# Two graph attention layers on one core: earlier loads, a second buffer of split words, and work moved between VectorE, ScalarE and GpSimd

## What was changed

The two halves of x are loaded on ScalarE's queue, and the adjacency loads of the second supertile are issued between the split products of layer 0 instead of behind them. The split words have two buffers, taken in turn; the second lies in memory that is free at the time. ScalarE compares one step ahead of the copy of split words in the first supertile, and copies the turned and projected groups of layer 0 but the last. In layer 0 the values s are summed in three parts over two supertiles, the mean of x is taken in four passes of one matmul, and two looks a supertile (three in the last but one) are taken there; layer 1 has three a supertile from its second on. Between the layers VectorE runs the epilogue itself and GpSimd the split products of groups 5 to 7; GpSimd sums the values group by group. At the end a new `finish` adds the two sides of each tile as it is summed, with ScalarE's scaling, and the wait for the last store stands behind the load of the flag.

```diff
-LOOK = (1, 2, 4, 5)
-LATE = NU * (NQ - 2)
-LATER_LOOK, LAST_LOOK = 5, 2
+LOOKS = {2: (5, 6), NQ - 2: (4, 5, 6)}
+LATE_LOOKS = {1: (2, 4, 6), NQ - 1: (1, 2, 3)}
+LATE = 11
 WEIGH = 2
-SUMS = 5
+MEAN_STEPS = (1, 2, 4, 5)
...
-        top = split[:, :, :, :, :, :].rearrange("p n b s r c -> p (n b s r c)").bitcast(BF16)\
-            .rearrange("p (n b s r c h) -> p n b s r c h", n=1, b=NB, s=2, r=2, h=2)[:, :, :, :, :, :, 1]
-        half_sums = enc[:, 0, :, :].rearrange("p t j -> p (t j)").rearrange("p (c f) -> p c f", f=F)
+        lots = NB * 2 * 2 * FD
+        other_split = [flat[:, 0:lots].rearrange("p (b s r c) -> p b s r c", b=NB, s=2, r=2) for flat in (
+            mask_t[:, NQ - 3].rearrange("p k t i -> p (k t i)").bitcast(F32),
+            enc[:, 1:3].rearrange("p u t j -> p (u t j)"))]
+        def parts_of(layer, g):
+            return split[:, :, :, :, :] if g % 2 == 0 else other_split[layer]
+        def top_of(layer, g):
+            return parts_of(layer, g).rearrange("p b s r c -> p (b s r c)").bitcast(BF16)\
+                .rearrange("p (b s r c h) -> p b s r c h", b=NB, s=2, r=2, h=2)[:, :, :, :, :, 1]
...
+        def s_lots(layer, q):
+            return 6 if layer else 2 if q < 2 else 4
...
+                eng.wait_ge(turned, KB * (NQ - 1) + 6 if g % 2 else 1)
+            if n > 1:
+                eng.wait_ge(w_vec, WEIGH * (n - 1))
+                eng.wait_ge(w_act, n - 1)
+            ops.tensor_tensor(parts_of(layer, g)[:, :, :, 0, :], val[:, cs, :].unsqueeze(2).broadcast_to([P, NB, 2, FD]),
                               bcol[:, :, cs].rearrange("p s b -> p b s").unsqueeze(3).broadcast_to([P, NB, 2, FD]),
-                              ALU.mult).then_inc(w_prod, 1)
+                              ALU.mult).then_inc(w_prod[g % 2], 1)
...
-            sp.dma_start(x_chunks[:, half:].rearrange("p (k b) d -> p k (b d)", b=NB), x_v[1])\
-                .then_inc(x_landed[1], 16)
...
             all_supertiles(sp, body)
-            store(1, NQ - 1)
-            sp.wait_ge(stored, 16 * 2 * NQ)
+            sp.wait_ge(out_end, 1)
+            sp.dma_start(out_v[NQ - 1], xout[:, :, :].rearrange("p t d -> p (t d)")).then_inc(stored, 16)
...
             for g in range(KB):
                 multiply(pool, nc.gpsimd, 0, g)
+                if g % KP == 1:
+                    load_adj(1, g // KP)
             def body(layer, q):
                 done = before(layer, q)
                 stages = {0: epilogue_sums, 1: epilogue_empty_rows, 2: epilogue_divide, 4: epilogue_norm,
                           5: epilogue_end}
-                loads = {0: (0,), 2: (1,), 4: (2,), 6: (3,)} if layer == 0 and not is_last(q) else {}
+                loads = {0: (0,), 2: (1,), 4: (2,), 6: (3,)} if layer == 0 and not (is_first(q) or is_last(q)) else {}
...
-            def sum_values():
...
+                    if layer == 0 and k == 3 and q >= 2:
+                        add_values(q - 2)
+            def change_layers():
+                multiply(pool, nc.gpsimd, 1, 5)
+                add_values(NQ - 2)
+                multiply(pool, nc.gpsimd, 1, 6)
+                pool.wait_ge(pdone[0], EPI[0] * NQ - 3)
+                nc.gpsimd.tensor_tensor(rstd, var, mhalf, ALU.pow).then_inc(pdone[0], 1)
+                multiply(pool, nc.gpsimd, 1, 7)
+                add_values(NQ - 1)
+            def add_values(g):
+                pool.wait_ge(grp_set, 3 * g + 1)
+                v = val[:, NB * g:NB * g + NB, 0:F]
+                if g == 0:
+                    nc.gpsimd.tensor_tensor(vsum[:, :, :], v[:, 0:2], v[:, 2:4], ALU.add).then_inc(val_summed, 1)
+                else:
+                    for h in range(2):
+                        pool.wait_ge(val_summed, 2 * g - 1 + h)
+                        nc.gpsimd.tensor_tensor(vsum[:, :, :], vsum[:, :, :], v[:, 2 * h:2 * h + 2], ALU.add)\
+                            .then_inc(val_summed, 1)
             for layer in range(2):
                 for q in range(NQ):
-                    body(layer, q)
                     if layer == 1 and is_first(q):
-                        sum_values()
-            pool.wait_ge(pdone[1], EPI[1] * NQ - 3)
-            nc.gpsimd.tensor_tensor(rstd, var, mhalf, ALU.pow).then_inc(pdone[1], 1)
+                        change_layers()
+                    else:
+                        body(layer, q)
+            pool.wait_ge(var_end, 1)
+            nc.gpsimd.tensor_tensor(rstd, var, mhalf, ALU.pow).then_inc(rstd_end, 1)
...
-            act.dma_start(x_chunks[:, 0:half].rearrange("p (k b) d -> p k (b d)", b=NB), x_v[0])\
-                .then_inc(x_landed[0], 16)
+            for h in range(2):
+                act.dma_start(x_chunks[:, h * half:(h + 1) * half].rearrange("p (k b) d -> p k (b d)", b=NB), x_v[h])\
+                    .then_inc(x_landed[h], 16)
...
+                nc.scalar.copy(w, top_of(layer, g).rearrange("p b s r c -> p b s (r c)")).then_inc(w_act, 1)
+            def copy_turned(g):
+                act.wait_ge(rows_turned, g + 1)
+                if later(g):
+                    act.wait_ge(projected, g)
+                apart(act, g)
+                nc.scalar.copy(xt[:, :, :], pg[:, 0:TI * F].rearrange("p (h i) -> p h i", i=P)).then_inc(xt_set, 1)
...
+                nc.scalar.copy(vv[:, g, :, 0:F], v[:, :, 0:F]).then_inc(grp_set, 1)
+                nc.scalar.copy(dd[:, g, :], v[:, :, F]).then_inc(grp_set, 1)
+                nc.scalar.copy(scol[:, 1, g, :], v[:, :, F + 1]).then_inc(grp_set, 1)
...
-                        keep_parts(0, k)
-                        if k == 3:
-                            exps_of_s(0)
+                        else:
+                            keep_parts(0, k - 1)
+                        if k == KB - 1:
+                            keep_parts(0, k)
+                        if k == 6:
+                            exps_of_s(0, 0, 2)
+                    if layer == 0 and is_second(q) and k == KB - 1:
+                        exps_of_s(0, 2, NQ)
                     if layer == 0 and is_last(q):
                         if k == 2:
...
                         if k >= 5:
                             keep_parts(1, k - 5)
                     if layer == 1 and is_first(q):
-                        if k == 2:
+                        if k == 1:
                             exps_of_d(1, NB * EARLY, NB * (EARLY + 1), 2)
-                        if k in (0, 1, 3, 4, 7):
-                            keep_parts(1, {0: 3, 1: 4, 3: 5, 4: 6, 7: 7}[k])
+                        if k in (0, 1, 4, 5, 7):
+                            keep_parts(1, {0: 3, 1: 4, 4: 5, 5: 6, 7: 7}[k])
                     if layer == 1 and is_second(q) and k == 1:
-                        exps_of_s(1)
+                        exps_of_s(1, 0, NQ)
+                    if layer == 0 and done is not None and k == 0 and not is_second(q):
+                        group_values(q - 2)
+                    if layer == 0 and done is not None and k == KB - 1 and not is_last(q):
+                        copy_turned(done[1])
                     if done is not None and done[0] == 1 and k == 5:
                         elu(done[1])
             all_supertiles(act, body)
...
-            elu(NQ - 1)
+            act.wait_ge(pdone[1], EPI[1] * (NQ - 1))
+            for t in range(TI):
+                act.wait_ge(tile_summed, t + 1)
+                nc.scalar.activation(num[:, t, :], part[:, t, 0, :], ACT.Copy, scale=acol[:, 1, 0, NQ - 1, t:t + 1])\
+                    .then_inc(side_scaled, 1)
+            act.wait_ge(low_end, 1)
+            nc.scalar.activation(tmp[:, :, 0:F], tmp[:, :, 0:F], ACT.Exp).then_inc(elu_exp, 1)
...
+            def sum_s(q0, q1, products, sums):
+                dve.wait_ge(s_first, products)
+                nc.vector.tensor_reduce(scol[:, 0, q0:q1, :].rearrange("p q t -> p (q t)"), s_prod[:, TI * q0:TI * q1],
+                                        AX.X, ALU.add).then_inc(s_set, 1)
+                dve.wait_ge(s_set, sums)
...
-                dve.wait_ge(w_prod, n + 1)
-                nc.vector.tensor_tensor(rest, split[:, 0, :, :, 0, :], top[:, 0, :, :, 0, :], ALU.subtract)\
+                dve.wait_ge(w_prod[g % 2], n // 2 + 1)
+                nc.vector.tensor_tensor(rest, both[:, :, :, 0, :], top[:, :, :, 0, :], ALU.subtract)\
                     .then_inc(w_vec, 1)
                 dve.wait_ge(w_vec, WEIGH * n + 1)
-                nc.vector.tensor_tensor(w[:, :, :, 2, :], rest, top[:, 0, :, :, 1, :], ALU.subtract)\
+                nc.vector.tensor_tensor(w[:, :, :, 2, :], rest, top[:, :, :, 1, :], ALU.subtract)\
...
-                    if k == 4:
-                        take_stats(*done)
                     if k == 6:
-                        copy_turned(NQ - 1)
-                    if k == 7:
                         group_values(NQ - 1)
                         dve.wait_ge(grp_set, 3 * NQ)
                         centre(1, NB * (EARLY + 1), NB * KB)
```

(158 more changed lines are left out.)

90 lines of the change are left out of this document (47 added, 43 removed).

## The computation

```python
def _L0_gnn_ref(h, adj, a):          # slope 0.01
    src, dst = h @ a[:D, 0], h @ a[D:, 0]
    e = src[:, None] + dst[None, :]
    e = jnp.where(e > 0, e, LEAKY_SLOPE * e)
    e = jnp.where(adj > 0, e, NEG_INF)
    return jax.nn.softmax(e, axis=1) @ h
def _L1_gnn_ref(h, adj, W, a):       # slope 0.2
    Wh = h @ W
    e = (Wh @ a1)[:, None] + (Wh @ a2)[None, :]
    e = jax.nn.leaky_relu(e, negative_slope=ALPHA)
    scores = jnp.where(adj > 0, e, NEG_INF)
    return jax.nn.elu(jax.nn.softmax(scores, axis=1) @ Wh)
x = _layernorm(x + _L0_gnn_ref(x, adj, L0_gnn_a), axis=-1)
x = _layernorm(x + _L1_gnn_ref(x, adj, L1_gnn_W, L1_gnn_a), axis=-1)
```

## Baseline

| what | value |
|---|---|
| time, median of 3 | 474.05 us (473.99 to 475.89) |
| profiled execution: time, span | 474.23 us, 472.6 us |
| mean granted TensorE clock | 0.977 |
| TensorE busy | 415.4 us (88%) |
| VectorE busy | 392.3 us (83%) |
| ScalarE busy | 384.1 us (81%) |
| GpSimd busy | 248.6 us (53%) |
| TensorE's products, idle before, most ended by L658 | 21.4 us |
| chain: TensorE, VectorE, GpSimd, ScalarE | 45%, 26%, 8%, 5% |

### Its profile

How to read it: one execution, slowest core, us unless ns; L and a number is a source line. 1 busy time by engine, 2 the same in 40 slices (tenths; PEclk the granted TensorE clock), 3 DMA queues, 4 the chain that set the end, 5 groups by cost and what they waited for, 6 DMA issues and landing times.

```text
span 472.6 us, 11753 instructions
## 1 busy us (share of the span) xinstructions
PE 415.4 (88%) x4484; PEld 400.5 (85%) x4484; DVE 392.3 (83%) x702; ACT 384.1 (81%) x552; POOL 248.6 (53%) x285
## 2 busy tenths in 40 slices
PE   1599499999999999999997876999999999999970
PEld 0478398989989998999997776999999999999970
DVE  3898479899898989989889998868686877888973
ACT  3769777877877788787679887999999999999910
POOL 4223256283653828448273464756665748395921
PEclk9999889999999999999999999999999999999995
DMA  5970999979799796997800000000000000000000
GB/s 107 99 70 2 84 107 90 100 64 102 64 80 95 60 97 50 100 86 62 88 2 12 2 2 23 1 1 24 3 24 12 11 20 3 24 1 24 1 24 15
DMA packets 22446, 21.67 MB, mean 46 GB/s; under 512 B 1281, under 2 KB 22401, under 8 KB 22401
## 3 DMA queue, kind: packets, MB, share of 16 engines
q0 software_dynamic: 17424, 16.78, 41.0%
q1 hardware_dynamic: 4448, 3.77, 2.7%
q10 hardware_dynamic: 528, 0.52, 0.3%
HBM read 69.30 MB, written 2.10 MB: 151 GB/s over the span
## 4 chain that ended last, share of the span: by engine, by line
PE 45%; DVE 26%; issue 11%; POOL 8%; ACT 5%; DMA 3%; DVEq 1%; POOLq 0%
PE acc L984 41%; DVE neg L647 7%; DVE pos L658 5%; ACT neg L534 4%; DVE scr L673 3%; DVE mask_t L585 3%; PE tb L916 2%; DMA enc<-in_adj 2%; DVE split L633 2%; DMA mask_t<-in_x 1%; POOL scr L285 1%; POOL scr L301 1%; POOL scr L282 1%; DVE bst L687 1%; POOL scr L280 1%
## 5 line engine op out<-in xcount | busy, mean ns | idle before, releaser
L534 ACT ACTIVATE neg<-srcb,dcol 128x512 int8<-128x512 f32 x512 | 362.4, 863 | 38.5 <-PE acc L984 36.8
L984 PE MATMUL acc<-wmov,pos 128*128 128x195 bf16 x2048 | 368.0, 250 | 21.4 <-DVE pos L658 19.8
L984 PE MATMUL acc<-wmov,neg 128*128 128x195 bf16 x2048 | 368.0, 250 | 0.0
L984 PEld LDWEIGHTS acc<-wmov,pos 128*128 128x128 fp8e4 x2048 | 203.0, 99 | 30.8 <-DVE pos L658 21.6
L984 PEld LDWEIGHTS acc<-wmov,neg 128*128 128x128 fp8e4 x2048 | 202.0, 99 | 1.6 <-issue 0.3
L658 DVE TENSOR_TENSOR pos<-neg,mask_t 128x1024 uint16<-128x1024 uint16 x128 | 109.3, 854 | 33.3 <-PE acc L984 21.8
L647 DVE TENSOR_TENSOR neg<-neg,mask_t 128x1024 uint16<-128x1024 uint16 x128 | 105.2, 822 | 2.4 <-ACT neg L534 1.9
L416 POOL DMA_DIRECT2D enc<-in_adj x31 | 24.5, 792 | 70.4 <-PE tb L916 69.3
L585 DVE TENSOR_SCALAR mask_t<-tb 128x512 uint32<-128x512 uint32 (+1 forms) x64 | 43.7, 683 | 15.4 <-PE tb L916 15.3
L916 PE MATMUL tb<-ident,enc 128*128 128x128 f32 x256 | 40.3, 282 | 8.6 <-DMA enc<-in_adj 8.6
L578 DVE SCALAR_TENSOR_TENSOR odd<-mask_t,odd 128x1024 uint32<-128x1024 uint32 x32 | 41.2, 1288 | 0.0
(11 more groups left out here) (107 smaller groups left out, 249.0 us busy)
## 6 DMA issues: line engine op xcount, KB each, us to landing
enc<-in_adj POOLq DMA_DIRECT2D x31, 512.0 KB, 10.3
x_rows<-xout SPq DMA_DIRECT2D x8, 128.0 KB, 6.4
resid<-x_rows SPq DMA_DIRECT2D x8, 128.0 KB, 2.1
out<-xout SPq DMA_DIRECT2D x8, 128.0 KB, 1.7
mask_t<-in_x ACTq DMA_DIRECT2D x1, 512.0 KB, 6.5
mask_t<-in_x SPq DMA_DIRECT2D x1, 512.0 KB, 7.5
enc<-in_adj POOLq DMA_DIRECT2D x2, 256.0 KB, 8.1
resid<-in_a SPq DMA_DIRECT2D x1, 64.0 KB, 5.0
```

Of the source, the lines that this page charges most:

```text
L534: ins = nc.scalar.activation(neg[:, k % SR, :, b], srcb[:, q % 2, :], ACT.Sign, bias=dcol[:, layer, c:c + 1])
L984: ins = nc.tensor.matmul(acc[t][:, side * WC:(side + 1) * WC], m[:, t * P:(t + 1) * P, b], wmov[:, c, side * WC:(side + 1) * WC], start=fi ...
```

## On the chip

The kernel now needs 3.6% less time.

| | before | with the change |
|---|---|---|
| time, median | 474.60 us (473.99 to 475.89) | 457.82 us (457.29 to 458.38) |
| profiled execution: time, span | 474.23 us, 472.6 us | 458.38 us, 456.7 us |
| mean granted TensorE clock | 0.977 | 0.983 |
| TensorE busy | 415.4 us (88%) | 411.2 us (90%) |
| VectorE busy | 392.3 us (83%) | 384.6 us (84%) |

The kernel takes 0.9639 of its time before, 95% interval 0.9624 to 0.9655: 16.8 us less.

A forecast was written before the change was run, and what follows sets the result against it. It took TensorE as the bound in most places, VectorE between the layers. Savings of 11 (start), 3 (between layers), 3 (tail) and 0.5 us (layer 0 interior), about 17.5, gave 456.5 us, range 451 to 463, 0.97 for faster.

The forecast's parts named there:

- The sum: Whole kernel: savings of 11 + 3 + 3 + 0.5, about 17.5 us.
- The interior of layer 0: Middle supertiles of layer 0: 0.5 us saved, since their starts lie 28.5 us apart, near eight TensorE steps.
- Layer 1: Layer 1: two more looks a supertile, about 3.4 us per 30, fit VectorE's idle time; no stall expected.
- strongest rival: Layer 1: looks beside GpSimd's epilogue cost 2.5 us over seven supertiles, early loads only move the wait; 477 us; slower 0.015.
- The first supertile: Start of layer 0: early loads remove 8.38 us of DMA from the chain; first sum at 52 us, 11 us saved.
- the work for s: First supertile: VectorE also sheds a product (1.22 us) and a sum (2.01 us), within the 11 us.
- Between the layers: From layer 0 to layer 1: VectorE is the limit; GpSimd's slow steps leave the chain; 3 us saved.
- the term of the AND: Between the layers: the AND at 290.30 us, 2.49 us beside GpSimd's wide sums, should be short; others took 0.69 us.
- The tail: Kernel end: about 1.5 us fewer VectorE steps, flag's load overlapping the last store; 2.5 to 3 us together.

## Looking back

### Why the forecast held in the sum and missed in its parts

**The main cause.** The kernel went from 474.6 to 457.8 us, and the largest single part of that is how many looks at the masks VectorE takes in a supertile, and in which steps. The change takes two or three in steps 4 to 6 of a supertile of layer 0, instead of four in steps 1, 2, 4 and 5, and the others in layer 1. With this alone in the kernel before, it took 6.0 us less (468.88 us); with this alone put back, the changed kernel took 8.3 us more (466.15 us), 2.3 us of which because the looks of the second supertile then met the sums of s that the change had moved there. The other large part is the first supertile, whose sum started at 63.14 us before and at 54.45 us after; putting the sums of s back into it cost 4.7 us (462.49 us).

**The sum: forecast 17.5 us, measured 16.8 us (15.9 between the two traces). This closeness is luck.** The interior of layer 0 gave 8.2 us more than forecast, and the first supertile (2.3 us), the stage between the layers (4.6 us) and layer 1 (2.7 us) together 9.6 us less. The errors cancelled.

**The interior of layer 0: forecast 0.5 us, measured 8.7 us. This step failed.** The forecast took TensorE as the limit there, because supertiles lay 28.5 us apart and eight steps at 3.66 us make 29.3. But 3.66 us was read between the two steps in which TensorE also turns and projects a group, and 28.5 us is already less than the 29.3 us that should be the least. An ordinary step is 3.20 us (2.77 of matmuls, 0.44 of turns), and with the extra work of four of its steps TensorE's own supertile is 27.0 us. The sums start that far apart with the change, and TensorE is busy for 26.88 us of it. The missing 1.5 us a supertile was VectorE's. It had 26.34 us of work in 28.60, and its four looks of 1.21 us stood in steps 1 to 5 behind a sum of 1.97 us. It fell behind there, and its idle time came in the last steps, where it waited up to 1.11 us for the next turned masks. Two looks in steps 5 and 6 fill that idle time instead. Its work of 26.34 us would have fitted into 27.0 us, so its distribution over the steps counted; but the number and the steps of the looks were changed together, and how much two looks in the early steps would have cost was not tried. Three looks in steps 4 to 6 of the seventh supertile cost nothing (26.86 us). With only the looks moved, the six supertiles took 161.81 us, as with the whole change; with the groups' copies put back on VectorE the kernel took 457.70 us, so the copies on ScalarE brought nothing that can be measured.

**Layer 1: forecast no stall, measured 2.7 us lost.** For most of the layer this step held: with three looks in steps 2, 4 and 6 the supertiles stay 22.58 us apart. It failed in the last one, where the looks stand in steps 1 to 3 with the judgement behind them in step 4. The chain of the changed kernel there, start us, us, what:

```profile
...
421.59 1.64 DVE odd L651
...
425.79 1.76 DVE odd L651
...
429.16 1.41 DVE odd L651
...
432.31 1.14 DVE strange L800
...
```

Beside GpSimd's epilogue a look takes up to 1.76 us instead of 1.21. From steady layer 1 to the last matmul took 148.99 us before, 151.69 with the change, 148.99 again with the looks put back, and 151.57 with the looks moved alone. The forecast's strongest rival, that the looks make VectorE the limit of all seven supertiles, came true in one of them. Its price of 477 us did not follow from its own terms: 2.5 us in seven supertiles, with nothing gained by the loads, would have given about 485 us.

**The first supertile: forecast 11 us by the early loads, measured 8.7 us. The size was near, the cause was mostly another.** With the loads late again the kernel took 458.98 us, only 1.2 us more, inside the uncertainty. The 8.38 us of DMA in the chain before were there because GpSimd came to its loads late, and it came late because each product waited for ScalarE's copy of the one before, up to 5.58 us. In the changed kernel with late loads it issued them at 41.7 instead of 47.5 us, and TensorE's longest wait for them was 2.3 instead of 6.2 us. What early loads alone would have brought in the kernel before is not known. What carried most of the gain, 5.3 of 8.7 us, was the work for s that left the supertile, 2.8 us of VectorE: put back, it delayed the first sum to 59.73 us, because ScalarE was idle for 6.96 us ahead of the exponentials of s, with its next signs in order behind them, and TensorE, with 0.59 us of work in 4 us, went on at a granted clock of 0.58. The forecast had counted this work, but as a side effect. The second buffer of split words, for which it claimed nothing, worked against the gain: with one buffer in layer 0 the kernel took 456.11 us, and TensorE's first matmul came at 19.76 us instead of 20.32 to 22.05 us in the kernels with two buffers and otherwise the same first supertile; from there to the first sum it took 32.53 us, where the others took 32.36 to 33.14. The share of ScalarE's comparison ahead of its copy, and of the mean in four passes, was not tried by itself; with the sums back, 3.4 us of the first supertile's gain remained for them, the loads and the buffers together.

In the changed kernel VectorE's slow instructions beside the second buffer's products ended 0.55 to 0.56 us after a product of GpSimd. That agrees with the Trainium skill, SBUF — State Buffer, section "Who interferes with whom": a VectorE instruction with two inputs in SBUF and a GpSimd instruction that reads SBUF take turns on a shared port, and the later one waits for the whole of the other. The subtraction shows it plainly: it began 0.12 us behind the product and took 1.50 us, where it takes 0.70 us alone. The XOR (2.19 against 0.69 us) began 0.56 us before the product, so by the recorded starts the product should have waited for it. What the traces show is that it began while GpSimd was issuing a load, with the product right behind. In the changed kernel up to 200 us, seven of VectorE's two-input instructions began so, with a two-input instruction of GpSimd right behind the load, and they took 1.32 to 2.22 us where 0.69 us is usual. An XOR and an AND that began during an issue with nothing right behind it took 0.69 and 0.68 us. So the load's issue alone did not hold VectorE; why the instruction behind it took its turn first stays open.

**Between the layers: forecast 3 us gained, measured 1.6 us lost. This step failed.** The forecast added up what left the chain (GpSimd's epilogue, a 2.49 us AND beside GpSimd's wide sums) and did not ask what each queue does in order. VectorE now runs the epilogue ahead of the split words of group 5, and ScalarE's copy of those words stands ahead of its comparison of step 5. So ScalarE was idle for 5.20 us, VectorE waited 3.15 us for signs, and TensorE had 1.85 us of work in 5 us and then a lower granted clock, 0.73 and 0.58. With that one copy moved behind the comparison the kernel took 454.99 us, though TensorE still had only 2.42 us of work in 5 us and a granted clock of 0.68 behind it; with the whole order of before it took 455.03 us. In the traces the stage took 74.88 us before, 76.45 with the change, 74.06 with the copy moved and 73.13 with the old order. So the term of the AND seems real: with the old order but without the wide sums it takes 0.69 us, and the stage is 1.75 us shorter than before. The new order lost 3.3 us against that, and even with the shorter stall it is no better than the old one.

**The tail: forecast 2.5 to 3 us, measured 2.8 us.** Here the terms were read from the rows and held. From the start of VectorE's last sum to the issue of the last store took 7.29 us (444.43 to 451.72) where it had taken 8.7 (457.5 to 466.21), and from there to the end of the span 4.98 us after 6.39, as the wait for the store stands behind the flag's load.

### What to carry to other kernels

A step time read from the chain is that of the steps beside it; before it is called the floor of a stage, it has to be compared with the plainest step, or the work of the engine in one whole period must be summed. Idle time of an engine counts only in the steps in which it can be used: try optional work in the steps in which the trace shows the engine waiting before those right after its largest task (here the number of looks and their steps were moved together, so the steps' share is argued). A late DMA in the chain can be a symptom of the queue that issues it, and work moved onto another engine costs what that engine's neighbours wait for in order, so each queue is to be read from instruction to instruction around the move.

### What the runs showed of the hardware

A second buffer made the kernel slower by 1.7 us, and what it changed ahead of the first matmul is that GpSimd worked at the same time as VectorE: a subtraction that met GpSimd's product took 1.50 us instead of 0.70. An XOR took 2.19 us instead of 0.69 where it began during GpSimd's issue of a load with a product right behind, and 0.69 us where no product stood behind the load or where it began no later than the issue. The same look took 1.21 us alone and up to 1.76 us beside GpSimd's epilogue. Where TensorE was starved for some microseconds (0.59 us of work in 4.00, or 1.85 in 5.00), the granted clock of the next 4 or 5 us was 0.58 of full speed on average, so that such a stall was paid for again afterwards: 16 matmuls took 2.74 us instead of 1.38.
